# Transposing the quantised rows of a gated block by DMA instead of on TensorE, one tile deeper

### What is the reference?

```python
def act_quant(x):
    scale = 127.0 / jnp.clip(jnp.max(jnp.abs(x), axis=-1, keepdims=True), EPS, None)
    q = jnp.clip(jnp.round(x * scale), -128.0, 127.0) / scale
    return x + jax.lax.stop_gradient(q - x)
def bitlinear(x, w):
    return act_quant(x) @ weight_quant(w).T      # weights: round(w / mean|w|) in -1, 0, 1
def _L0_ffn_ref(x, w_gate, w_up, w_down):         # w_gate, w_up: 2048 x 512; w_down: 512 x 2048
    g = bitlinear(x, w_gate)
    u = bitlinear(x, w_up)
    h = jnp.square(jax.nn.relu(g)) * u
    return bitlinear(h, w_down)
x = x + jnp.tanh(g_xattn[0]) * _L0_xattn_ref(_layernorm(x), ctx_768, Wq, Wk, Wv, Wo, bo)
x = x + jnp.tanh(g_ffn[0]) * _L0_ffn_ref(_layernorm(x), w_gate, w_up, w_down)
```

### What was edited?

The quantised rows are unmarked first, in SBUF, as bf16, and a transposing DMA on SyncE's queue turns them: one transfer of 128 x 512 for the input and one of 128 x 2048 for the hidden rows of a tile. The down projection of a tile moves to the step after, its finish to the step after that. Gate and up are done in two halves of 1024 columns over all four PSUM banks instead of four quarters over two alternating pairs. GpSimd, not VectorE, multiplies the probabilities by the inverse sums. The loops are unrolled over four tiles instead of two. The core of the diff:

```diff
--- before.py
+++ after.py
...
         x_marked = sb("x_marked", [P, DIM], F32)
-        xq_t = sb("xq_t", [P, DIM], BF16)
-        quarter_max = sb("quarter_max", [P, QUARTERS], F32)
+        xq = sb("xq", [P, DIM], BF16)
+        xq_t = sb("xq_t", [P, 2, DC, P], BF16)
+        hq_t = sb("hq_t", [P, FC, P], BF16)
...
+        relu = staged[:, 0:HALF]
+        relu_sq = staged[:, HALF:2 * HALF]
         hidden = staged[:, FFN:2 * FFN]
-        hq_t = staged[:, 2 * FFN:5 * FFN // 2].bitcast(BF16)
+        hq = staged[:, 2 * FFN:5 * FFN // 2].bitcast(BF16)
+        y_sb = staged[:, 5 * FFN // 2:3 * FFN].rearrange("p (s n) -> p s n", s=2)
...
+            def turns_before(self, d):
+
+                return 16 * QUAD * self.k + 16 * (self.o + d)
+
+            def turns(self, d):
+
+                return self.turns_before(d + 1)
...
+                def turn_hidden(s, d):
+
+                    wait(sp, hq_done[0], s.through(d))
+                    wait(sp, hq_done[1], s.through(d))
+
+                    wait(sp, down_done, s.before(d))
+                    sp.nop(nofuse=True)
+                    sp.dma_start_transpose(hq_t[:, :, :], hq[:, :]).then_inc(hq_turned, 16)
+
+                def turn_input(s, d):
+                    wait(sp, xq_done, s.through(d))
+
+                    wait(sp, up_done[1], s.before(d - 1))
+                    sp.nop(nofuse=True)
+                    sp.dma_start_transpose(xq_t[:, s.par(d), :, :], xq[:, :]).then_inc(xq_turned, 16)
 
                 def step(s):
+                    if s.has(-2):
+
+                        wait(sp, y_done, s.through(-2))
+                        sp.nop(nofuse=True)
+                        sp.dma_start(out[s.quad(-2), s.ring(-2)], y_sb[:, s.par(-2), :]).then_inc(y_stored[s.par(-2)], 16)
+                    if s.has(-1):
+                        turn_hidden(s, -1)
                     if s.has(4):
 
-                        sp.wait_ge(xf_low_done, s.through(2))
+                        wait(sp, xf_low_done, s.through(2))
                         load_xf(s, 4)
                     if s.has(3):
 
-                        sp.wait_ge(x1_done, s.through(1))
+                        wait(sp, x1_done, s.through(1))
                         load_x(s, 3)
-                    if s.has(0):
-
-                        sp.wait_ge(x1_done, 1)
-                        sp.wait_ge(y_done, s.through(0))
-                        sp.dma_start(out[s.pair(0), s.par(0)], y_sb[:, s.par(0), :]).then_inc(y_stored[s.par(0)], 16)
+                    if s.has(1):
+                        turn_input(s, 1)
...
+                def normalise(s, d):
+                    wait(pool, inv_done, s.through(d))
+                    inv = prob_inv[:, :].rearrange("p (h u) -> p h u", u=1).to_broadcast([P, HEADS, KEYS])
+                    nc.gpsimd.tensor_tensor(probs_by_head, probs_by_head, inv, ALU.mult).then_inc(probs_ready, 1)
+
                 def step(s):
                     if s.has(2):
                         root(var1_ready, s, 2, rstd1, var_eps1, rstd1_done)
+                    if s.has(3):
+                        low_part(s, 3)
                     if s.has(1):
                         root(var2_ready, s, 1, rstd2, var_eps2, rstd2_done)
-                    if s.has(3):
-                        low_part(s, 3)
...
-                def unmark_hidden(s):
-                    wait(act, ht_done[1], s.through(0))
-                    nc.scalar.activation(hq_t[:, FFN // 2:FFN], ht_ps[1].bitcast(I16), ACT.Copy, bias=-LOW_MARK).then_inc(hq_ready[1], 1)
+                def unmark_hidden(s, d):
+                    wait(act, h_marked_done[1], s.through(d))
+
+                    wait(act, hq_turned, s.turns_before(d))
+                    nc.scalar.activation(hq[:, HALF:FFN], h_marked[:, HALF:FFN], ACT.Copy, bias=-ROUND).then_inc(hq_done[1], 1)
 
...
                 def step(s):
-                    if s.has(0):
-                        square_quarter(s, 0)
-                        square_quarter(s, 1)
                     if s.has(1):
                         probs_high(s, 1)
+                    if s.has(-1):
+                        mark_hidden(s, -1)
                     if s.has(0):
-                        square_quarter(s, 2)
-                        square_quarter(s, 3)
+                        relu_half(s, 0)
+                        square_half(s, 0)
+                    if s.has(-1):
+                        unmark_hidden(s, -1)
                     if s.has(3):
                         high_part(s, 3)
                     if s.opens(-1):
                         scale_down(2)
                         scale_down(3)
-                    if s.has(0):
-                        mark_hidden(s)
-                        unmark_hidden(s)
                     if s.has(1):
                         mark_input(s, 1)
+                    if s.has(0):
+                        relu_half(s, 1)
                     if s.has(2):
                         exponentials(s, 2)
+                    if s.has(0):
+                        square_half(s, 1)
...
                 def gate_up(s, n):
                     if n == 0:
 
-                        wait(pe, xq_ready, s.through(0))
-                    if n >= 2:
-                        wait(pe, hidden_done[n - 2], s.through(0))
-                    for m, w in enumerate((w_gate, w_up)):
-                        for c in range(DC):
-                            last = nc.tensor.matmul(gu_ps[:, n % 2, m, :], xq_t[:, P * c:P * (c + 1)],
-                                                    w[:, c, 512 * n:512 * (n + 1)], start=(c == 0), stop=(c == DC - 1))
-                    last.then_inc(gu_done[n], 1)
-
-                def transpose_hidden(s, n):
-                    wait(pe, h_marked_done[n], s.through(0))
-                    for c in range(FC // 2):
-                        at = n * FFN // 2 + P * c
-                        last = nc.tensor.transpose(ht_ps[n][:, P * c:P * (c + 1)], h_bits[:, at:at + P, 0], ident_b[:, :])
-                    last.then_inc(ht_done[n], 1)
-
-                def transpose_input(s, d):
-                    wait(pe, x_marked_done, s.through(d))
-                    for c in range(DC):
-                        last = nc.tensor.transpose(xt_ps[:, P * c:P * (c + 1)], x_bits[:, P * c:P * (c + 1), 0], ident_b[:, :])
-                    last.then_inc(xt_done, 1)
-
-                def down(s, chunks):
-                    for n in range(2):
-                        if n * FC // 2 in chunks:
-                            wait(pe, hq_ready[n], s.through(0))
-                    if 0 in chunks:
-                        if s.opens(0):
-                            wait(pe, weight_done, PIECES)
-
-                        wait(pe, y_done, s.before(0))
-                    for c in chunks:
-                        last = nc.tensor.matmul(y_ps[:, :], hq_t[:, P * c:P * (c + 1)], w_down[:, c, :],
+                        wait(pe, xq_turned, s.turns(0))
+
+                    wait(pe, hidden_done[1 - n], s.count(n))
+                    for m, w, done in ((0, w_gate, gate_done), (1, w_up, up_done)):
+                        for q in range(2):
+                            cols = slice(HALF * n + 512 * q, HALF * n + 512 * (q + 1))
+                            for c in range(DC):
+                                last = nc.tensor.matmul(gu_ps[:, m, q, :], xq_t[:, s.par(0), c, :], w[:, c, cols],
+                                                        start=(c == 0), stop=(c == DC - 1))
+                        last.then_inc(done[n], 1)
+
+                def down(s, d):
+                    if s.opens(-d):
+                        wait(pe, weight_done, PIECES)
+
+                    wait(pe, y_done, s.before(d))
+                    wait(pe, hq_turned, s.turns(d))
+                    for c in range(FC):
+                        last = nc.tensor.matmul(y_ps[:, :], hq_t[:, c, :], w_down[:, c, :],
                                                 start=(c == 0), stop=(c == FC - 1))
-                    if FC - 1 in chunks:
-                        last.then_inc(down_done, 1)
+                    last.then_inc(down_done, 1)
 
                 def step(s):
-                    if s.has(0):
-                        gate_up(s, 0)
-                        gate_up(s, 1)
                     if s.has(1):
                         transpose_probs(s, 1)
                     if s.has(0):
-                        gate_up(s, 2)
-                        gate_up(s, 3)
+                        gate_up(s, 0)
                     if s.has(1):
                         attend(s, 1)
                     if s.has(2):
-                        make_scores(s, 2, range(DC - 1))
+                        make_scores(s, 2)
                     if s.has(0):
-                        transpose_hidden(s, 0)
-                    if s.has(2):
-                        make_scores(s, 2, range(DC - 1, DC))
-                    if s.has(0):
-                        transpose_hidden(s, 1)
```

(143 more changed lines are left out.)

144 lines of the change are left out of this document (70 added, 74 removed).

### What does the profiler show before the change?

One profiled execution on the slowest core, in us unless ns is written; L12 is line 12 of the kernel. 1 busy time (PEld: TensorE's weight loads), 2 busy tenths in 40 slices (PEclk: granted clock), 3 DMA queues, 4 the chain that ended last, 5 costly groups with the idle time before them and its releaser, 6 DMA issues.

```text
span 1332.6 us, 21398 instructions
## 1 busy us (share of the span) xinstructions
PE 1281.4 (96%) x7289; PEld 848.3 (64%) x7416; DVE 1123.8 (84%) x2462; ACT 754.0 (57%) x1038; POOL 199.7 (15%) x216
## 2 busy tenths in 40 slices
PE   7768999999999999999999999999999999999996
PEld 5535666666666666666666666666666666666663
DVE  4969888888888888888888888888888888888885
ACT  3754555555566555555566555555566555555554
POOL 1022011101132111111122111111122110111000
PEclk9889999999999999999999999999999999999999
DMA  9732111111113111111112211111111111111100
GB/s 391 258 130 100 43 46 39 39 47 40 42 37 121 42 39 39 47 39 45 34 47 88 68 38 47 39 47 32 47 39 45 34 47 39 47 31 47 31 25 17
DMA packets 35188, 82.46 MB, mean 62 GB/s; under 512 B 3946, under 2 KB 3946, under 8 KB 32609
## 3 DMA queue, kind: packets, MB, share of 16 engines
q1 hardware_dynamic: 34589, 78.03, 17.2%
q10 hardware_dynamic: 580, 4.20, 1.0%
HBM read 57.86 MB, written 24.35 MB: 62 GB/s over the span
## 4 chain that ended last, share of the span: by engine, by line
PE 86%; DVE 3%; issue 2%; ACT 1%; POOL 0%; ACTq 0%; DVEq 0%; POOLq 0%
PE gu_ps L975 31%; PE o_ps L962 16%; PE y_ps L1002 16%; PE s_ps L58 16%; PE gu_ps L983 4%; PE s_ps L950 2%; PE gu_ps L989 1%; ACT v_sb L854 1%; DVE staged L1158 0%; ACT staged L891 0%; DVE probs L1059 0%; DVE staged L1082 0%; POOL v_sb L815 0%; DVE score_max L1053 0%; DVE w_down L1160 0%
## 5 line engine op out<-in xcount | busy, mean ns | idle before, releaser
L870 ACT ACTIVATE staged<-gu_ps 128x512 f32<-128x512 f32 x256 | 153.1, 598 | 230.9 <-PE gu_ps L975 230.5
L975 PE MATMUL gu_ps<-w_gate,xq_t 128*128 128x512 bf16 x961 | 259.3, 379 | 4.5 <-DVE xq_t L1144 0.9
L975 PE MATMUL gu_ps<-w_up,xq_t 128*128 128x512 bf16 x1024 | 262.8, 379 | 0.0
L1002 PE MATMUL y_ps<-w_down,staged 128*128 128x512 bf16 x960 | 228.5, 380 | 3.6 <-issue 0.2
L891 ACT ACTIVATE staged<-staged,h_scale 128x1024 f32<-128x1024 f32 x128 | 140.3, 1144 | 148.9 <-DVE h_scale L1098 148.9
L820 POOL TENSOR_TENSOR rstd<-var_eps,neg_half 128x1 f32<-128x1 f32 x128 | 74.1, 579 | 994.7 <-DVE var_eps L1048 647.0
L1082 DVE TENSOR_TENSOR staged<-staged,gu_ps 128x512 f32<-128x512 f32 x256 | 174.9, 683 | 53.1 <-ACT staged L874 53.0
L962 PE MATMUL o_ps<-v_sb,pt_high 128*128 128x512 f32 (+1 forms) x640 | 213.4, 415 | 3.4 <-DVE pt_low L1072 2.9
L58 PE MATMUL s_ps<-a_sb,xf_high 128*128 128x308 f32 x1024 | 191.4, 309 | 0.0
L1085 DVE TENSOR_REDUCE quarter_max<-staged 128x1 f32<-128x512 f32 x256 | 175.6, 686 | 8.8
L975 PEld LDWEIGHTS gu_ps<-w_up,xq_t 128*128 128x128 bf16 x1024 | 100.2, 98 | 120.8
(11 more groups left out here) (112 smaller groups left out, 1509.3 us busy)
## 6 DMA issues: line engine op xcount, KB each, us to landing
xf_sb<-in_x_feat SPq DMA_DIRECT2D x64, 256.0 KB, 2.6
x_sb<-in_x_tok SPq DMA_DIRECT2D x64, 256.0 KB, 2.6
y<-staged SPq DMA_DIRECT2D x64, 256.0 KB, 2.0
staged<-in_wg_t SPq DMA_DIRECT2D x4, 1024.0 KB, 15.3
staged_up<-in_wu_t SPq DMA_DIRECT2D x4, 1024.0 KB, 23.2
staged<-in_wd_t ACTq DMA_DIRECT2D x4, 1024.0 KB, 7.1
a_scr<-a_out SPq DMA_DIRECT2D x12, 308.0 KB, 4.4
a_raw<-a_scr SPq DMA_DIRECT2D x3, 1232.0 KB, 5.3
```

Source lines behind the costliest of these rows:

```text
L870: nc.scalar.activation(relu[:, n % 2, :], gu_ps[:, n % 2, 0, :], ACT.Relu).then_inc(relu_done[n], 1)
L975: last = nc.tensor.matmul(gu_ps[:, n % 2, m, :], xq_t[:, P * c:P * (c + 1)], w[:, c, 512 * n:512 * (n + 1)], start=(c == 0), stop=(c == DC ...
L1002: last = nc.tensor.matmul(y_ps[:, :], hq_t[:, P * c:P * (c + 1)], w_down[:, c, :], start=(c == 0), stop=(c == FC - 1))
```

### How fast was the old version?

| | |
|---|---|
| median of 3 runs | 1334.1 us (1331.85 to 1337.51) |
| span of the profiled execution | 1332.6 us |
| TensorE matmuls busy | 1281.4 us (96%) |
| TensorE weight loads busy (overlap) | 848.3 us (64%) |
| VectorE busy | 1123.8 us (84%) |
| ScalarE busy | 754.0 us (57%) |
| GpSimd busy | 199.7 us (15%) |
| moved by DMA | 82.46 MB, mean 62 GB/s |

### Did it help?

Run time went down by 3.2%.

The changed kernel takes 1292.6 us (median of 4 runs, 1288.7 to 1293.1) against 1335.3 us before (median of 4 runs beside it, with the three of the table above among them): ratio 0.968, 95% interval 0.966 to 0.971, so 42.8 us or 3.2% faster. The span of the profiled execution went from 1332.6 to 1290.4 us.

What follows compares the result with a forecast made beforehand. TensorE was taken to bound the kernel: 1334 - 83 (transposes gone) + 26 (new waits) + 8 (pipeline ends) = 1285 us. Range: eight times in ten between 1248 and 1400 us; faster 0.57, within half a per cent 0.07, slower 0.36.

Steps and rivals of the forecast that it cites:

- TensorE sets the tile, so the transposes' time comes back: Whole tile: TensorE, busy 18.89 of 19 us, bounds the kernel, so time is won by what leaves it.
- that term, 1.3 us a tile or 83 us: TensorE's queue: hidden rows' transposes 1.1 us and the input's about 0.2 leave it, saving 83 us over 64 tiles.
- A new wait of 0.4 us a tile for the normalising product on GpSimd, 26 us: Between last sum and probabilities' transposes: product estimated at 1.6 us on GpSimd, adding 0.4 us of waits a tile, 26 us.
- The two ends of the deeper pipeline, 8 us: Kernel's start and end: one transfer each way and one more unmarking of about 1.02 us add about 8 us.
- the sum: Whole kernel: the forecast's addition of its terms, 1334 - 83 + 26 + 8 = 1285 us.
- The transfer is hidden if it lands within 7 us: Before the down projection: 7 us are left for the hidden rows' transfer, estimated at 5.2 us, so it stays off the path.
- the outcome in which it gets slower: Before the down projection: slow transposing transfer makes TensorE wait 2 us or more a tile; about 1400 us; slower 0.36.
- the 1400 us put on about 9: Hidden rows' transfer: taking about 9 us or more to land, it grows the period to about 20 us, kernel about 1400.

### Why was the prediction right, and which of its steps were not?

**TensorE sets the tile, so the transposes' time comes back: right.** The tile period fell from 18.98 to 17.81 us, and 1.17 x 63 intervals = 74 us is the whole gain, more than the 42.8 us that were left of it in the end. This is the main cause, and two runs show it from both sides. With 20 matmuls of the transposes' size added to each tile of the changed kernel the period went back to 18.93 us and the kernel took 1353.2 us. With 17 of the 20 transposes of a tile left out of the kernel before, and nothing else changed, the period was 18.12 us and the kernel took 1284.1 us. By these two runs the transposes make up 1.0 to 1.1 of the 1.17 us, and what else was changed has the remaining 0.05 to 0.16 us.

**The size of that term, 1.3 us a tile or 83 us, was 11% too high.** The two gaps in TensorE's queue that hold eight transposes each, 0.43 and 0.67 us, were counted whole. With a single transpose left in each, the first still took 0.04 us and the second 0.13 (657.29 to 657.42), so the second was not transposes alone. The runs price one transpose at 0.051 to 0.056 us, so 20 of them at 1.0 to 1.1 us.

**A new wait of 0.4 us a tile for the normalising product on GpSimd, 26 us: wrong.** That was the step that failed most. The product takes 1.23 us there, not the 1.6 us that was estimated, and TensorE is at its down projection while it runs. With the product back on VectorE the period stayed at 17.81 us and the kernel took 1286.6 us, so the move costs nothing in a steady tile. What it costs comes once, at the first tile, where the product queues behind the splitting of the values on GpSimd: TensorE waits 12.2 us instead of 8.5, so 3.7 us, not 26.

**The two ends of the deeper pipeline, 8 us: too small.** The first tile starts 3.6 us later, which is the product's queueing just named, and the last stretch is 12.2 us longer, 15.8 us together. At the end nothing overlaps the transfer any more: TensorE waits 8.1 us for marking, unmarking and the last 4.3 us transfer. Before that the single set of gate and up buffers lets it wait 3.9 us between the two halves of the last tile, and the next eight gate matmuls take 3.58 us instead of 1.89, with a granted clock of 0.50 while they run.

**The batch changes were not in the sum: 15 us missed.** At each of the three, the new batch's folded weights and values are split into high and low parts, and GpSimd subtracts for 5.4 us and, a tile later, for 5.8 us. In the kernel before that cost 0.45 us each time. In the changed kernel it costs 16.3 us in all: 10.1 us in the three tiles of the first subtraction and 6.2 us in those of the second, for two reasons.

The reason for the larger part was tested. The order of the steps now puts VectorE's small product y_scale, 128 numbers with both inputs in SBUF, under the first subtraction: it takes 4.18 us instead of 0.15. TensorE then waits 2.0 us, and in two of the three cases it runs some 3.4 us at a lower granted clock after it. Written as a tensor_scalar, the same product takes 0.20 us and these tiles lose nothing; the three batch changes then cost 9.2 us instead of 16.3, and the kernel takes 1282.5 us, 6.5 to 10 us less. The held product ends with GpSimd's operation to 0.01 us, while a far larger one of VectorE's with an input in PSUM, 128 x 640, runs beside the same operation in its usual 0.8 us. The Trainium skill's page "GPSIMD Engine Reference", section "8. Key points", says that GpSimd shares its SBUF interfaces with VectorE and contends with VectorE instructions that have two inputs in SBUF; this trace agrees, with 4.18 us against 0.15. The trace of the kernel before had already shown it once, in its first tile, where normalising the probabilities, with two inputs in SBUF, took 3.04 us instead of 0.80 beside GpSimd's subtraction:

```profile
92.16 4.53 POOL L815 TENSOR_TENSOR v_sb<-v_raw,v_sb 128x2048 fp32r<-128x2048 f32 x1 [0.76 <-ACT v_sb L854]
94.31 3.04 DVE L1068 TENSOR_TENSOR probs<-probs,prob_inv 128x616 f32<-128x616 f32 x1
```

The other part is a wait for the split values, v_sb, 1.8 us each time (2.3 with y_scale out of the way) instead of 0.18. By the traces it comes from ScalarE's order: its part of the split ends 1.7 us later within the tile than before, and GpSimd starts behind it. No run moved that part, so this reason is read and not tested.

**The transfer is hidden if it lands within 7 us: right.** It lands in 4.3 us (5.2 was the estimate), and 7.5 us pass from its issue to the down projection. (The 7 us were taken from a period of 17.7 us, though the terms of the sum give 18.1; it is 17.81.) Made twice, one behind the other, the rows are there 8.7 us after the issue; TensorE waits 0.77 us in the tile looked at, and the kernel takes 1345.6 us. So the outcome in which it gets slower needed about twice the transfer time, and at 8.7 us it costs far less than the 1400 us put on about 9. The Trainium skill's page "Advanced Engine Details and Errata", section "X-Bar Transpose (TRN2)", says that transposing DMAs are as fast as regular ones. This trace does not speak against it: 512 KB turned in 4.3 us against 256 KB plain in 2.8 to 3.2 us.

The errors nearly cancel: the sum forecast -83 + 26 + 8 = -49 us, and the trace has -74 + 15 + 1 + 16 = -42 us. The forecast time, 1285 us, lies 8 us from the measured one, but that closeness is luck: a wait in every tile that is not there stood in for losses at the first tile, the batch changes and the end that are.

### What carries over to other kernels?

When TensorE sets the period of a pipeline, price each small matmul or transpose at its spacing in the queue, and a transfer that replaces it at nothing as long as its time from issue to landing fits between the producer's end and TensorE's need. Then walk through the edges separately: the first tile, the last two and every irregular tile, where other engines run long operations. A tiny VectorE operation with two SBUF inputs in front of a critical one can stand still for as long as GpSimd's operation lasts; a form with one tensor input and a pointer did not.

### What did the runs show of the hardware that was not expected?

- One transposing DMA of 128 x 2048 bf16 (512 KB, 256-byte packets) landed in 4.3 us, one of 128 x 512 in 2.4 us: 384 KB more in 1.9 us, by these two about 207 GB/s.
- SyncE's queue was held 1.85 us by issuing the large one and 1.19 us by the small one, against 0.33 to 0.4 us for most plain transfers; the load of xf_sb issued next to the large one took 0.92 us.
- After 2.04 us without work, TensorE ran some 3.4 us at about half speed (1.2 instead of 2.4 GHz; granted clock 0.92 over that tile) in two of three cases, which cost 1.5 us, nearly as much again as the wait. After 2.3 us, in the kernel with the tensor_scalar, it did so once in three times, and after 1.80 us in none of three. What decides it was not settled.
- A 128x1 tensor_tensor on VectorE with two SBUF inputs took 4.18 us three times and 3.45 to 3.46 us three times beside a long GpSimd tensor_tensor, and 0.15 us otherwise. It ended each time with the GpSimd operation beside it.
